# Reordering the rows of the resident q and k stacks: row of the head, then part

### What does this kernel compute?

```python
x = x + 0.5 * ffn(layernorm(x))
x = x + attn(layernorm(x))          # 16 heads of 8 channels
x = x + 0.5 * ffn(layernorm(x))
# attn: q, k, v = split(x @ W_qkv_v.T @ W_qkv_u.T); softmax(q k' / sqrt(8)) v; @ W_o_v.T @ W_o_u.T
# ffn:  shared swiglu + one routed expert of 32 per token (top-1, x scaled by a sigmoid)
```

### What does the change do?

The loads of lines 429 and 430 walk their source in another order. Before, the outermost dimension of the DRAM side is the part (n of them, for k a repeat of step 0), and the 8 rows of the head come inside. After, the 8 rows are outermost and the parts come inside. The partitions of the stack are filled in the order of the source, so row d of part c moves from partition c * 8 + d of its block to partition d * n + c, for q and k alike. Sizes, number of DMAs, semaphores and their order in the queue stay as they are.

```diff
@@ load_stacks
-                            sp.dma_start(q_stack[r][rows, :, :, :].rearrange("p a l t -> p (a l t)"), q).then_inc(stack_loaded[r], 16)
+                            sp.dma_start(q_stack[r][rows, :, :, :].rearrange("p a l t -> p (a l t)"), q.rearrange("n d t -> d n t"))\
+                                .then_inc(stack_loaded[r], 16)
                             sp.dma_start(k_stack[r][rows, :, :].rearrange("p l t -> p (l t)"),
-                                         k.unsqueeze(0).broadcast_to([n, HD, 2 * SEQ])).then_inc(stack_loaded[r], 16)
+                                         k.unsqueeze(1).broadcast_to([HD, n, 2 * SEQ])).then_inc(stack_loaded[r], 16)
```

### What does the profiler show before the change?

How to read it: one execution, slowest core, us unless ns; L and a number is a source line. 1 busy time by engine, 2 the same in 40 slices (tenths; PEclk the granted TensorE clock), 3 DMA queues, 4 the chain that set the end, 5 groups by cost and what they waited for, 6 DMA issues and landing times.

```text
span 652.8 us, 13759 instructions
## 1 busy us (share of the span) xinstructions
PE 553.9 (85%) x4592; PEld 217.0 (33%) x4593; DVE 453.2 (69%) x832; ACT 381.0 (58%) x814; POOL 148.1 (23%) x236
## 2 busy tenths in 40 slices
PE   2984999925588999999999998999999976899991
PEld 2643344413221222222222221222224443534440
DVE  6552343446279999999999997999996566433442
ACT  2210344404512899999999997999997733133440
POOL 2472144525410000000000000000000042224552
PEclk9987899967755899999999998999999979889996
DMA  9996232222241000100001010000000000111114
GB/s 227 317 338 207 75 86 83 60 75 97 69 150 43 30 2 3 46 7 24 29 2 51 2 45 8 3 2 2 3 2 2 2 28 23 33 38 52 50 38 138
DMA packets 52303, 40.69 MB, mean 62 GB/s; under 512 B 4905, under 2 KB 49598, under 8 KB 52240
## 3 DMA queue, kind: packets, MB, share of 16 engines
q1 hardware_dynamic: 49168, 35.58, 18.4%
q0 software_dynamic: 3072, 4.28, 1.9%
HBM read 26.85 MB, written 14.88 MB: 64 GB/s over the span
## 4 chain that ended last, share of the span: by engine, by line
PE 65%; DVE 12%; DMA 10%; issue 5%; SPq 4%; ACT 2%; POOL 2%; POOLq 0%; ACTq 0%; DVEq 0%
PE bank L1398 21%; PE pair L1375 17%; PE pair L1263 7%; PE bank L1280 4%; DVE rowmax L1030 4%; DMA xe<-rows 4%; PE pair L1272 3%; DMA k_stack<-k_parts 2%; PE pair L1123 2%; POOL rows L513 2%; PE bank L1251 1%; PE pair L1115 1%; PE bank L1186 1%; ACT oT L746 1%; PE bank L1387 1%
## 5 line engine op out<-in xcount | busy, mean ns | idle before, releaser
L1030 DVE TENSOR_REDUCE rowmax<-pair 128x1 f32<-128x1024 f32 x256 | 295.1, 1219 | 23.2 <-PE pair L1375 23.1
L733 ACT ACTIVATE arena<-bank 128x512 f32<-128x512 f32 x500 | 271.2, 597 | 34.6 <-PE bank L1387 27.6
L1375 PE MATMUL pair<-k_stack,q_stack 48*128 48x512 bf16 x512 | 164.9, 408 | 16.6 <-DVE rowmax L1030 8.9
L1398 PE MATMUL bank<-arena 128*32 128x256 f32 x2048 | 161.6, 393 | 3.0 <-ACT oT L746 0.7
L1387 PE MATMUL bank<-q_stack,k_stack 51*128 51x512 bf16 x500 | 153.0, 388 | 0.4 <-ACT arena L733 0.4
L520 POOL DMA_INDIRECT y<-yb,slot_token x64 | 63.0, 984 | 101.4 <-ACT yb L646 79.9
L980 DVE TENSOR_TENSOR arena<-pair,arena 128x256 f32<-128x256 f32 x64 | 27.2, 425 | 82.2 <-ACT arena L641 59.6
L1398 PEld LDWEIGHTS bank<-arena 128*32 128x32 f32 x2048 | 43.5, 108 | 99.3 <-issue 65.2
L1375 PEld LDWEIGHTS pair<-k_stack,q_stack 48*128 48x128 bf16 x512 | 28.5, 95 | 124.9 <-DVE rowmax L1030 82.6
L1263 PE MATMUL pair<-w_exp,xeT 128*64 x128 | 68.6, 619 | 0.4 <-ACT xeT L636 0.4
L1265 PE MATMUL pair<-w_exp,xeT 128*64 128x512 f32 x128 | 68.6, 619 | 0.0
(11 more groups left out here) (187 smaller groups left out, 570.3 us busy)
## 6 DMA issues: line engine op xcount, KB each, us to landing
xe<-rows SPq DMA_DIRECT2D x64, 66.0 KB
w_exp<-in_r_gate SPq DMA_DIRECT2D x4, 1024.0 KB
w_exp<-in_r_up SPq DMA_DIRECT2D x4, 1024.0 KB
w_exp<-in_r_down SPq DMA_DIRECT2D x8, 512.0 KB
rows<-empty_row SPq DMA_DIRECT2D x1, 2112.0 KB, 12.1
rows<-empty_row SPq DMA_DIRECT2D x32, 66.0 KB
xnT<-y SPq DMA_DIRECT2D x8, 256.0 KB, 3.5
q_parts<-arena SPq DMA_DIRECT2D x12, 128.0 KB, 2.6
```

The costliest lines, as they stand in the source:

```text
L733: nc.scalar.activation(prob[c % 2 * GH + head_of(u, c, k)], ring_bank("score", STEPS * u + i), ACT.Exp, scale=SCALE).then_inc(prob_ready, 1)
L1030: nc.vector.tensor_reduce(rowmax[u % 2][:, m:m + 1], pair[j % 2][:, :], AX_X, ALU.max).then_inc(smax_read, 1)
L1375: ins = nc.tensor.matmul(pair[j % 2][:, part * BANK:(part + 1) * BANK], q_stack[r][rows, half, l, t * P:(t + 1) * P], k_stack[r][rows, l, ...
L1398: ins = nc.tensor.matmul(bank[6][32 * h:32 * (h + 1), cols], v_grp[u % 2][:, c, h, :], prob[c % 2 * GH + h][:, cols], start=(c == 0 and w ...
```

### How long did it take before?

| | us |
|---|---|
| median of 3 timed runs | 648.98 |
| lowest, highest | 648.26, 650.77 |
| the profiled execution, its own time | 654.53 |
| its span, first to last instruction | 652.8 |
| TensorE busy | 553.9 (85%) |
| VectorE busy | 453.2 (69%) |
| ScalarE busy | 381.0 (58%) |
| GpSimd busy | 148.1 (23%) |

### Faster or slower?

Change in run time: -1.5%.

The changed kernel takes 639.86 us (median of 4 runs, 638.49 to 640.53) against 649.83 us (648.26 to 650.77) for the kernel before in the same comparison: ratio 0.9846, 95% interval 0.9818 to 0.9875. That is 10.0 us less; 640.7 was forecast, as 8.25 us less than the 648.98 of the three runs before. The profiled execution took 639.84 us, with a span of 638.1.

What follows compares the result with a forecast made beforehand. With TensorE 85% busy, the prediction saw the gain in two waits for k_stack loads draining through few DMA engines. -3.92 - 4.33 = -8.25 us, from 648.98 to 640.7 us; range 637.9 to 645.3.

Steps and rivals of the forecast that it cites:

- Both waits: TensorE idle for k_stack: 3.92 us before attention's first block, 2.76 us in the ninth unit's second half.
- (a): q and k loads: eight engines at 22 GB/s each, 4.5 us a group; issues set the pace, last landing 2.6 us.
- the rival of no effect: Loads bound by something the spread doesn't touch, such as a fixed cost of each; 649.0 us, chance 0.08.
- (b): Before attention's first block: group 0 lands at 173.3 us, TensorE is ready at 174.32, so the 3.92 us wait goes.
- margin of 1.0 us: Before the first block: group 0's load was to land at 173.3 us, TensorE's projections to end at 174.32.
- (c): Ninth unit's second half: group 7 lands at 389.3 us, wanted at 391.95; wait and recovery go, 4.33 us.
- the recovery behind the wait: At group 7, the rest of the 4.33 us after TensorE's 2.76 us idle; the restarted matmul runs slower.
- (d): Sync queue's issue cost for the loads: no change taken, hidden by 1 us in (b) and 2.6 in (c).
- (e): TensorE's clock, at half level when unit 0 opens: nothing taken, bounds 0 to -3 us, +1 if it rises later.
- Half a gain: Rival: one stall goes, the other is replaced, for instance because group 0 lands late; 644.9 us, chance 0.12.
- The sync queue never came near its limit: Slower rival: costlier issues make the sync queue the bound and unit 0 waits for m; 663 us, chance 0.04.

Runs made afterwards that it cites:

- groups 0 and 7 alone: Kernel before with the new row order only in the loads of groups 0 and 7, the six between keeping the old one; 639.88 us, ratio 0.9837.
- the nine reductions: New row order for group 0 only, plus nine idle VectorE reductions ahead of its first block maximum; 647.85 us, ratio 0.9979 against the kernel before.
- group 7 alone: Kernel before with the new row order only in group 7's loads, the other seven groups keeping the old one; 642.9 us, ratio 0.9899.
- group 0 alone: Kernel before with the new row order only in group 0's loads, the other seven groups keeping the old one; 644.1 us, ratio 0.9909.

### Why was the prediction right, point by point?

- **What bounds the kernel.** Both waits were where the prediction had them, and no third one was hidden: groups 0 and 7 alone give the whole gain.
- **(a) Transfer.** Right in its kind. The tail left the share, and the issues set the pace. The latency of the last load, taken as 2.6 us, can be read where the first block waited for it in the new order, in three profiles with fast projections: 2.4 us from issue to block with the nine reductions, and 2.6 in the first two kernels with a split xe load. The rate of 22 GB/s for an engine holds, with 20 to 21, for loads that mostly give it several rows; for one row of 4 KB each it was 9, which looks like the fixed cost that the prediction had kept for the rival of no effect and had dismissed. At twelve loads a group it is hidden, at 24 it decides.
- **(b) Group 0.** Predicted 3.92 us; 4.0 in the profile, 3.5 by the time of group 7 alone against the changed kernel. The margin of 1.0 us was there because TensorE did the projections mostly at the half level: where they took 4.3 to 4.4 us instead of 5.6 to 5.9, in the profiles of three later kernels, the first block still waited 0.4 to 0.6 us for the load. The prediction didn't price that.
- **(c) Group 7.** Predicted 4.33; 4.7 by the time of group 0 alone, 4.3 in three profiles and 5.7 in one. This is the term that was mis-sized, and in it the recovery behind the wait: 1.6 us was read from one execution, another shows 2.9.
- **(d) Issues.** Unchanged, 7.4 us for twelve. The price of a k issue followed the number of parts and not the number of engines.
- **(e) The clock.** Nothing was taken. Unit 0 still opens at the half level; its length from the first m transfer to the second grew by 0.35 us, within the bounds.
- **The sum.** 8.25 predicted, 10.0 and 10.5 measured in two comparisons, inside the range. That 639.86 lies only 0.8 us from the forecast 640.7 is in part luck: the kernel before came out 0.85 us higher in the comparison than in its first three runs, and the gain was 1.7 us larger than the sum. The two waits one at a time add up to 8.2; the surplus of about 2 us appears only against the kernel that has both, and one of its profiles places 1.3 of it in (c). The rest is open.
- **The rivals.** Half a gain would have needed a wait left, and there is none. No effect is out. The 5.5 us between the executions, which spoke for half a gain, lay in the second feed-forward stage. The sync queue never came near its limit in attention, with 199.0 - 191.0 = 8 us of cover before the first m transfer, but did in the feed-forward stage.

### What carries over to other kernels?

Look at the outermost count of both sides of a DMA before looking at its bytes: with 3 or 2 there, a load of 96 or 64 KB kept three or two of sixteen engines busy, as far as the shares tell, and a DMA share that ends in a tail of 0.12 and 0.06 while somebody waits is how a profile shows it. Reordering costs nothing where the consumer doesn't care for the order of the rows; splitting costs issues and, it seems, a fixed time for each load, and can turn the issuing queue into the bound. And only the loads that somebody waits for count: two of eight here.

### What did the runs show of the hardware that was not expected?

- Loads that give each of eight engines one row of 4 KB, one behind the other, took 0.43 us each (75 GB/s over 13.4 us, at a share of 0.51 to 0.56 in the rows shown), more than twice what the bytes take at 22 GB/s.
- An issue of a k load to 24 partitions costs the sync queue 0.67 us in the new order and 0.70 in the old one, one to 8 partitions 0.29. A q load to 24 partitions cost 0.66 to 0.73 us in both orders, but 0.45 and 0.29 where its rows stood in one run.
- The same stop of 2.75 us on TensorE cost 4.3 us in one execution and 5.7 in another, with 3.7 and 7.5 us until full-speed matmuls were back behind it.
- Two transfers to the two halves of the partitions: the Trainium skill (DMA: Bandwidth & Descriptors, Rules for kernel authors) advises against such a split, since both halves use the same engines anyway. For the xe load the measurement differs: a single transfer whose outermost count is 2 landed in 4.79 us, its two halves of 64 rows in 2.15. The landing alone is meant; the whole kernel lost 5.5 us by the added issues until the fills were gathered.
